# Routing work of a token group placed one step earlier in attention, with the base of the places added on TensorE

## The diff under test

In step FINAL, GpSimd does gates, fill, places and the first copy right after `lower` of tile 0, and the other seven copies later in the same step. ScalarE takes the exponential of the gates at the end of step FOLLOW, VectorE inverts in tile 0 of step FINAL. The base is put into the ranks in PSUM by one product of a row of ones with the row of bases, and ScalarE's copy then writes places and the new base together; VectorE's two additions (`put`) go, in the expert stage too. In steps 3, 5 and 7 the division of tile 2 of the batch before stands between mask and sink of tile 1.

```diff
+        places_base = sb("places_base", [P, (GN + 1) * E])
+        place, base = places_base[:, 0:GN * E].rearrange("p (t e) -> p t e", t=GN), places_base[:, GN * E:]
+        one_row = sb("one_row", [P, P])
...
         def rank(pe, k):
-            if k == 0:
-                pe.wait_ge(route_set, 3)
+            if k:
+                pe.wait_ge(ranked, k)
+            else:
+                pe.wait_ge(route_set, 4)
+                pe.wait_ge(based, 1)
-            pe.matmul(ps_route[:, 0:GN * E], earlier[:], picks, start=True, stop=False, skip_group_check=True)
+            pe.matmul(ps_route[:, 0:(GN + 1) * E].rearrange("p (t e) -> p t e", e=E), one_row[0:1, :], wide(base[0:1, :], GN + 1),
+                      start=True, stop=False, skip_group_check=True)
+            pe.matmul(ps_route[:, 0:GN * E], earlier[:], picks, start=False, stop=False, skip_group_check=True)
...
         def ranks_copy(act, k):
             act.wait_ge(rank_done, k + 1)
-            act.wait_ge(based, k + 1)
-            act.copy(ranks[:], ps_route[:, 0:(GN + 1) * E]).then_inc(ranked, 1)
-        def put(dve, k):
-            dve.wait_ge(ranked, k + 1)
-            dve.wait_ge(based, k + 1)
-            dve.tensor_tensor(place[:], ranks[:, 0:GN * E].rearrange("p (t e) -> p t e", t=GN), wide(base[:], GN), ALU.add).then_inc(placed, 1)
-            dve.wait_ge(placed, k + 1)
-            dve.tensor_tensor(base[:], base[:], ranks[:, GN * E:(GN + 1) * E], ALU.add).then_inc(based, 1)
+            if k:
+                act.wait_ge(rt_step, ROUTE * k)
+            if k > 1:
+                act.wait_ge(handed, HAND * (k - 2) + 1)
+            act.copy(places_base[:], ps_route[:, 0:(GN + 1) * E]).then_inc(ranked, 1)
...
 # ScalarE, body(b)
-                    if b in FINAL:
-                        odds_by_table(act, FINAL[b])
                     if not last:
                         xT_copy(b + 1)
...
                     if b in FOLLOW:
                         ranks_copy(act, FOLLOW[b])
+                        odds_by_table(act, FOLLOW[b])
...
 # GpSimd, body(b)
                     lower(b, 0)
+                    if b in FINAL:
+                        gates(pool, FINAL[b])
+                        fill(pool, FINAL[b])
+                        places(pool, FINAL[b])
+                        scatter(pool, FINAL[b], COPIES[0:1])
                     if not last:
                         keys(b + 1, 0)
                     if b in BEGIN:
                         deviation2(pool, BEGIN[b])
-                    if b - 1 in FINAL:
-                        scatter(pool, FINAL[b - 1], COPIES[2:4])
                     lower(b, 1)
                     if b in FINAL:
-                        gates(pool, FINAL[b])
-                        fill(pool, FINAL[b])
-                    if b - 1 in FINAL:
-                        scatter(pool, FINAL[b - 1], COPIES[4:6])
+                        scatter(pool, FINAL[b], COPIES[1:3])
                     lower(b, 2)
                     if b == 1:
                         rsqrt(2)
-                    if b in FINAL:
-                        places(pool, FINAL[b])
-                    if b in FINAL and last:
-                        scatter(pool, FINAL[b], COPIES[0:2])
                     if not last:
                         bias_add(b + 1)
+                    if b in FINAL:
+                        scatter(pool, FINAL[b], COPIES[3:5])
                     lower(b, 3)
                     if not last:
                         keys(b + 1, 1)
                     if b in FINAL:
-                        scatter(pool, FINAL[b], COPIES[2:8] if last else COPIES[0:2])
-                    if b - 1 in FINAL:
-                        scatter(pool, FINAL[b - 1], COPIES[6:8])
+                        scatter(pool, FINAL[b], COPIES[5:8])
...
 # VectorE, body(b), after mask_scores(b, s)
+                        routing = b in BEGIN or b in FINAL
+                        if s == 1 and routing:
+                            finish(b - 1, 2, False)
+                            if b in BEGIN:
+                                variance2(dve, BEGIN[b])
                         sink_zeros(b, s)
-                        routing = b in BEGIN or b in FINAL
...
                         find_lowest(b, s)
                         if s == 0 and b > 1:
+                            if b in FINAL:
+                                invert(dve, FINAL[b])
                             residual(b - 2)
                             batch_stats(dve, b - 2)
-                            if routing:
-                                finish(b - 1, 2, False)
-                            if b in BEGIN:
-                                variance2(dve, BEGIN[b])
-                        if s == 1 and b in FINAL:
-                            invert(dve, FINAL[b])
-                            put(dve, FINAL[b])
...
 # VectorE, routing(u) of the expert stage
-                    if u in (3, 36):
-                        put(dve, k)
```

More of the change, by code:

```diff
@@ L163, in flamingo_block @@
         share = sb("share", [P, GN, TOP])
-        base = sb("base", [P, E])
-        place = sb("place", [P, GN, E])
-        ranks = sb("ranks", [P, (GN + 1) * E])
+        places_base = sb("places_base", [P, (GN + 1) * E])
+        place, base = places_base[:, 0:GN * E].rearrange("p (t e) -> p t e", t=GN), places_base[:, GN * E:]
+        one_row = sb("one_row", [P, P])
         put_f = sb("put_f", [P, GN, TOP])
@@ L268, in flamingo_block @@
         compared, inverted = sem("compared"), sem("inverted")
-        rank_done, ranked, placed, based = sem("rank_done"), sem("ranked"), sem("placed"), sem("based")
+        rank_done, ranked, based = sem("rank_done"), sem("ranked"), sem("based")
         handed = sem("handed")
@@ L453, in ranks_copy @@
             act.wait_ge(rank_done, k + 1)
-            act.wait_ge(based, k + 1)
-            act.copy(ranks[:], ps_route[:, 0:(GN + 1) * E]).then_inc(ranked, 1)
-        def put(dve, k):
-            dve.wait_ge(ranked, k + 1)
-            dve.wait_ge(based, k + 1)
-            dve.tensor_tensor(place[:], ranks[:, 0:GN * E].rearrange("p (t e) -> p t e", t=GN), wide(base[:], GN), ALU.add).then_inc(placed, 1)
-            dve.wait_ge(placed, k + 1)
-            dve.tensor_tensor(base[:], base[:], ranks[:, GN * E:(GN + 1) * E], ALU.add).then_inc(based, 1)
+            if k:
[3 more added lines that the diff above has]
+            act.copy(places_base[:], ps_route[:, 0:(GN + 1) * E]).then_inc(ranked, 1)
         def places(pool, k):
             r = ROUTE * k
-            pool.wait_ge(placed, k + 1)
+            pool.wait_ge(ranked, k + 1)
             pool.wait_ge(rt_step, r + 18)
-            pool.tensor_tensor(each[:], pick[:], place[:].unsqueeze(2).to_broadcast([P, GN, TOP, E]), ALU.mult).then_inc(rt_step, 1)
+            pool.tensor_tensor(each[:], pick[:], place.unsqueeze(2).to_broadcast([P, GN, TOP, E]), ALU.mult).then_inc(rt_step, 1)
             pool.wait_ge(rt_step, r + 19)
@@ L495, in hand_out @@
             at = HAND * i
-            dve.wait_ge(based, i + 3)
-            dve.scalar_tensor_tensor(out=count[:], in0=base[:], scalar=1.0 - TILE, in1=first_row,
+            dve.wait_ge(ranked, i + 2)
+            dve.scalar_tensor_tensor(out=count[:], in0=base, scalar=1.0 - TILE, in1=first_row,
                                      op0=ALU.add, op1=ALU.subtract).then_inc(handed, 1)
@@ L545, in rest_count @@
             at = HAND * EARLY
-            dve.wait_ge(based, NG + 1)
+            dve.wait_ge(ranked, NG)
             for i, short in enumerate((HALF, 0)):
-                dve.scalar_tensor_tensor(out=count_two[:, i], in0=base[:], scalar=-float(short), in1=first_row,
+                dve.scalar_tensor_tensor(out=count_two[:, i], in0=base, scalar=-float(short), in1=first_row,
                                          op0=ALU.add, op1=ALU.subtract).then_inc(handed, 1)
@@ L904, in _ @@
                 pool.memset(ones[:], 1.0).then_inc(route_set, 1)
+                pool.memset(one_row[:], 1.0).then_inc(route_set, 1)
                 pool.tensor_copy(earlier[:], earlier_in).then_inc(route_set, 1)
@@ L1067, in _ @@
                 dve.memset(taken, 0.0).then_inc(route_set, 1)
-                dve.tensor_copy(base[:], first_row).then_inc(based, 1)
+                dve.tensor_copy(base, first_row).then_inc(based, 1)
                 for b in range(2, B):
```

## The program it belongs to

```python
x = x + tanh(g_xattn[0]) * attention(layernorm(x), ctx, mask, wq, wk, wv, wo)   # softmax over 77 keys
xf = layernorm(x).reshape(T, d)                  # T = 2048 tokens
probs = softmax(xf @ router_w + router_b)        # 4 experts
top_p, top_i = top_k(probs, 2)
top_p = top_p / sum(top_p)
gates = zeros((T, 4)).at[arange(T)[:, None], top_i].add(top_p)
h = silu(einsum('td,edf->etf', xf, w1)) * einsum('td,edf->etf', xf, w3)
out = einsum('te,etd->td', gates, einsum('etf,efd->etd', h, w2))
x = x + tanh(g_ffn[0]) * out
```

## The kernel as it stood

| what | before |
|---|---|
| median of 3 runs | 536.32 us |
| time of the profiled execution | 537.76 us |
| its span | 536.0 us |
| TensorE (PE) busy | 490.5 us, 92% |
| GpSimd (POOL) busy | 378.2 us, 71% |
| VectorE (DVE) busy | 366.1 us, 68% |
| ScalarE (ACT) busy | 304.3 us, 57% |

### Profiler output for the unedited kernel

One profiled execution on the slowest core, in us unless ns is written; L12 is line 12 of the kernel. 1 busy time (PEld: TensorE's weight loads), 2 busy tenths in 40 slices (PEclk: granted clock), 3 DMA queues, 4 the chain that ended last, 5 costly groups with the idle time before them and its releaser, 6 DMA issues.

```text
span 536.0 us, 11521 instructions
## 1 busy us (share of the span) xinstructions
PE 490.5 (92%) x3658; PEld 444.4 (83%) x3658; DVE 366.1 (68%) x811; ACT 304.3 (57%) x724; POOL 378.2 (71%) x341
## 2 busy tenths in 40 slices
PE   8999998998977999899989898999999999999882
PEld 6556776776756899899979798899999999999771
DVE  2578888999895367867788898866656665664220
ACT  3025556555434266677555555576767676767550
POOL 1435666358767088899777898887787778879991
PEclk9969999999988799999999999999999999999997
DMA  9999882001112200122211122211211121111111
GB/s 271 355 394 408 347 321 97 21 20 42 42 40 102 59 22 31 32 57 42 47 30 31 22 64 48 50 32 31 42 21 30 31 40 20 20 24 29 21 13 18
DMA packets 32393, 45.14 MB, mean 84 GB/s; under 512 B 9709, under 2 KB 28781, under 8 KB 32109
## 3 DMA queue, kind: packets, MB, share of 16 engines
q1 hardware_dynamic: 24807, 34.66, 18.9%
q0 software_dynamic: 6576, 8.92, 9.7%
q10 hardware_dynamic: 960, 0.94, 0.7%
HBM read 33.50 MB, written 21.82 MB: 103 GB/s over the span
## 4 chain that ended last, share of the span: by engine, by line
PE 37%; DVE 13%; POOL 7%; issue 4%; ACT 2%; DVEq 1%; POOLq 0%; ACTq 0%
PE ps_gu L1723 23%; PE ps_y L1740 11%; POOL w_lo L1514 5%; DVE w_lo L1577 3%; DVE hid_lo L1586 2%; DVE ps_gu L1582 2%; PE ps_gu L1769 1%; POOL out_x L1523 1%; ACT hid_hi L1431 1%; PE ps_x L1710 1%; DVE y_out L1605 1%; DVE used_two L602 1%; DVEq L1339 1%; PE ps_y L1780 1%; DVE total L413 1%
## 5 line engine op out<-in xcount | busy, mean ns | idle before, releaser
L1514 POOL TENSOR_TENSOR w_lo<-w,w_hi 128x512 fp32r<-128x512 f32 x152 | 210.1, 1439 | 62.8 <-ACT w_hi L1410 62.1
L1723 PE MATMUL ps_gu<-xt_hi,w_hi 128*128 128x256 f32 x512 | 147.2, 288 | 1.0 <-POOL w_lo L1514 0.7
L1723 PE MATMUL ps_gu<-xt_lo,w_hi 128*128 128x256 f32 x512 | 144.1, 281 | 0.0
L1723 PE MATMUL ps_gu<-xt_hi,w_lo 128*128 128x256 f32 x512 | 144.0, 281 | 0.0
L1410 ACT CAST w_hi<-w 128x512 fp32r x152 | 94.5, 623 | 9.6 <-issue 9.4
L1723 PEld LDWEIGHTS ps_gu<-xt_hi,w_hi 128*128 128x128 f32 x512 | 96.5, 188 | 2.7 <-POOL w_lo L1514 2.6
L1424 ACT ACTIVATE act_g<-ps_gu 128x256 f32<-128x256 f32 (+1 forms) x152 | 56.2, 370 | 71.0 <-PE ps_gu L1723 55.0
L1723 PEld LDWEIGHTS ps_gu<-xt_hi,w_lo 128*128 128x128 f32 x512 | 96.3, 188 | 0.0
L1723 PEld LDWEIGHTS ps_gu<-xt_lo,w_hi 128*128 128x128 f32 x512 | 96.3, 188 | 0.0
L1582 DVE TENSOR_TENSOR ps_gu<-act_g,ps_gu 128x256 f32<-128x256 f32 x128 | 54.4, 425 | 43.7 <-ACT act_g L1424 40.7
L1740 PE MATMUL ps_y<-w_hi,hid_hi 128*128 128x256 f32 x256 | 73.4, 287 | 8.3 <-DVE hid_lo L1586 8.0
(11 more groups left out here) (210 smaller groups left out, 883.0 us busy)
## 6 DMA issues: line engine op xcount, KB each, us to landing
grouped<-in_pad SPq DMA_DIRECT2D x1, 10296.0 KB
w<-in_L_ffn_w SPq DMA_DIRECT2D x8, 1024.0 KB, 12.6
w2s<-in_L_ffn_w SPq DMA_DIRECT2D x4, 1024.0 KB, 13.7
xg<-grouped SPq DMA_DIRECT2D x16, 256.0 KB, 2.7
out_x<-xall SPq DMA_DIRECT2D x8, 256.0 KB
xall<-in_x SPq DMA_DIRECT2D x1, 1024.0 KB, 13.3
xall<-in_x SPq DMA_DIRECT2D x1, 768.0 KB, 7.5
ctxT<-in_ctx_t SPq DMA_DIRECT2D x2, 308.0 KB, 5.2
```

What stands on the lines that cost most here:

```text
L1514: pool.tensor_tensor(w_lo[:, f % NB], unit_weights(e, f), w_hi[:, f % NB].bitcast(F32), ALU.subtract).then_inc(w_lo_done, 1)
L1723: mm = pe.matmul(ps_gu[f % NB][:, m, 0:n], lhs, rhs[:, a, c, 0:n], start=(k == 0), stop=(k % (3 * DC) == 3 * DC - 1), skip_group_check=True)
```

## Measured

The edit cost 0.99% of the run time.

The kernel became slower: 542.87 us against 537.48 us (medians of 16 runs each), a ratio of 1.0099 with a 95% interval of 1.0073 to 1.0124. That is 5.4 us. The profiled execution took 543.49 us with a span of 541.7 us, 5.7 us more than the span before.

What follows compares the result with a forecast made beforehand. It took the routed steps to be bound by a chain of waits, ScalarE behind GpSimd behind VectorE. Adding 2 us, 0.5 us and little in the expert stage, it wrote 536.3 + 2.3 = 538.6 us, 8 in 10 between 533.0 and 542.5.

Steps and rivals of the forecast that it cites:

- Where the kernel is bound: Routed attention steps: GpSimd's lowering sits in the loop; in step 5 tile 1's lowering would begin some 4.3 us later.
- step 7 to begin about 2 us late: Attention: GpSimd's delays in step 5, partly given back in step 6, would make step 7 start about 2 us late.
- The ordering operation: Step 6, VectorE: an operation that took 3.18 us behind a busy GpSimd should fall to some 0.2 us.
- The last step: Step 7: the same packing delays tile 1 by 3 us more, and tile 3, ahead of the tail, by about 0.5.
- little in the expert stage: Expert stage: little change, no size given, as TensorE sets the pace at the units concerned and `put` was beside it.
- The gain of VectorE's removed additions: Steps 5 and 7: taking both additions of `put` off VectorE saves 1.12 and an estimated 0.2 us, some 2.7 in all.

## Looking back

### Why the direction was right and the size was not

The main cause of the measured outcome is GpSimd's new order in steps 5 and 7. With it alone put back, and everything else of the change kept, the kernel took 537.33 us against 542.87 us (ratio to the kernel before 1.0009 instead of 1.0099). The forecast was 2.3 us more than the kernel before, though its own terms add up to 2.5; measured were 5.4 us more. It also started from 536.3 us, the median of 3 runs, where 16 runs gave 537.48 us.

What the parts of the kernel took in the profiles, in microseconds:

| kernel | steps 5 and 6 | step 7 to the last residual | expert stage |
|---|---|---|---|
| before | 37.6 | 36.6 | 348.9 |
| changed | 42.4 | 34.6 | 353.3 |
| changed, GpSimd's order put back | 36.2 | 38.1 | 351.8 |
| changed, only the copies spread as before | 37.4 | 37.7 | 352.5 |
| before, with the product of a row alone | 35.8 | 36.6 | 350.7 |

**Where the kernel is bound: right.** The prediction said that GpSimd's lowering of a tile sits in the loop in the routed steps, and that gates, places and a copy ahead of tile 1 would delay it by 4.3 us. With 3.1 us of gates, fill and places and one copy ahead of tile 1, the lowering came 9.45 us after that of tile 0 instead of 4.75: a delay of 4.7 us.

**The first step that failed: "step 7 to begin about 2 us late".** The prediction took most of GpSimd's delay to be hidden or given back by step 6. Counted from the start of step 5, step 7 began 4.8 us late (42.4 instead of 37.6 us). All three profiles of kernels with this order show 42.0 to 42.4 us, the four with the old order 35.8 to 37.6, so this is no accident of one profile. VectorE waited 6.09 us for the attended values, 1.36 for the turned ones and 1.08 for the next scores, because ScalarE's copies queue behind the late exponential and TensorE's products behind those. TensorE's clock, which the prediction left out, was at 1.2 GHz for 6.8 us behind this wait. The ordering operation did shrink from 3.18 to 0.17 us, as forecast, and step 6 gave back 1.9 us.

**The last step: wrong sign.** The prediction added 0.5 us for step 7, at the lowering of tile 3; in the profile the step was 2.0 us shorter instead. Tile 3 was lowered 19.4 instead of 17.6 us after the step's start, but what follows it took 15.2 instead of 19.0 us: the kernel before still ran at 1.2 GHz from 175 to 180 us there, the changed one at 2.4. The two errors cancel by luck: from the start of step 5 to the last residual the profiles show 74.16 and 76.93 us, 2.8 us against a forecast of 2.5.

**The second step that failed: "little in the expert stage".** The forecast of 538.6 us ended with attention. In the profiles the expert stage took 353.27 us instead of 348.85, 4.4 us more, with the same work but for two additions. The kernel with GpSimd's order put back tells which part goes with the order. Three parts make up the 4.4 us:

- 0.4 us in the first units, which every kernel with the row product shows.
- 1.8 us in units 34 to 36, where the granted clock was at 1.2 GHz for 3.5 us. With the order put back it stayed at 2.4 GHz, and these units lost 0.3 us.
- 2.2 us in units 46 to 54. The clock was at 1.2 GHz here too, but it does not explain the loss: with the order put back it stayed at 2.4 GHz and the same units lost the same 2.2 us.

The kernel with the order put back also gained 1.1 us in units 30 to 32, which the changed kernel did not. So at the start of the last unit the changed kernel stands 2.6 us behind it within this stage, 1.5 us of it in units 34 to 36. That is what the new order costs there, in these two profiles.

Ahead of the lower clock TensorE had idled in both kernels alike: in three stretches of 2 us, from 268.4 us on before and from 270.2 us on after, it was busy 1.11, 0.90 and 1.71 us before and 1.06, 0.95 and 1.67 us after. The change did not make that pause. The Trainium skill, "TensorE: Matmul & The Clock Gate", in Part 1 says that the throttled clock is the default and that activity releases it. In attention the trace agrees: TensorE was busy 1.59 of 5 us from 120 us on and ran at 0.60 of its clock in the 5 us behind. In the expert stage equal pauses had unequal ends, so there a pause alone does not forecast it.

**How much of the 5.4 us goes with the clock.** Granted clock and time go together over the runs. Of the 42 runs of the kernel before that ran beside the experiments, the 20 with a mean granted clock of 0.972 to 0.976 took 536.3 us in the mean; the three of the changed kernel in this range took 540.1 us. So some 3.8 us is loss at an equal clock, and the rest, an estimated 1.6 us, goes with the lower clock: the median clock was 0.966 in the changed kernel, 0.973 before. With only three runs on one side the split is rough. The kernel with all eight copies packed behind tile 1, whose attention was the longest at 87.5 us, had 0.962 and 546.89 us.

**Which part of the order costs.** By the medians both do. With the eight copies spread as before but gates and places still ahead of tile 1, the kernel took 540.22 us (1.0054, interval 1.0020 to 1.0087). With the copies packed, gates and places behind tile 1 and three copies directly after them, it took 546.89 us (1.0171), more than with them ahead of it. So it isn't a matter of tile 1: eight copies of 1.3 us in one step cost time at both placings that were tried, and 8 us of routing work behind tile 1 cost most.

**The gain of VectorE's removed additions: not in the total.** The forecast counted 2.7 us for them on VectorE. With the product of a row alone, and no additions, the kernel took 537.30 us (1.0012, interval 0.9987 to 1.0037). In its profile steps 5 and 6 were 1.8 us shorter and the expert stage 1.8 us longer; that the one pays for the other in every run is not shown. The division's new place between mask and sink is worth nothing measurable either: with it put back, the changed kernel took 542.13 us (1.0088).

**What stays open.** All profiles of kernels with the row product show an expert stage of 350.7 to 353.3 us against 348.85 us before, yet three of these kernels equal the kernel before in the median. Why the additions' removal should slow units 46 to 54 is not shown: two idle additions in their place took that loss away in the kernel with GpSimd's old order, where another of 1.5 us came in units 8 to 14 at a lower clock, and changed nothing in the one with the new order. Nor is it known why the clock fell in units 34 to 36 with one order and not with the other. There is one profile of each kernel, so how often its falls of the clock come is open.

### What to carry to other kernels

Side work on an engine that a pipelined loop passes once per tile is best dealt out in small pieces between the tiles: here two copies of 1.3 us at a time, spread over steps 5 and 6, left the time at that of the kernel before, and eight in step 5 did not. Before moving such work "one step earlier", sum the engine's whole step: here it took GpSimd 24 us, the gaps of its copies included, to get through a step that had lasted 15. Operations removed from a nearly full VectorE were no gain in the total here. And a stall in one stage can cost more behind it through TensorE's clock: compare runs at an equal granted clock, and compare a suspect stretch with a second kernel in which the clock did not fall, before putting its loss down to the clock.

### What the runs showed of the hardware

A small VectorE operation with its inputs in SBUF stood still until GpSimd paused, over more than one GpSimd instruction. In the kernel before the ordering operation on 128x16 elements began at 138.36 and took 3.18 us, to 141.54, while GpSimd ran almost without a gap (its timeline, kernel before):

```profile
138.06 0.96 POOL L487 DMA_INDIRECT grouped<-shared,place_at  x1 [0.30 <-issue]
139.05 1.23 POOL L850 TENSOR_TENSOR score<-score,lowest 128x616 f32<-128x616 f32 x1
140.22 1.27 POOL L844 TENSOR_TENSOR xall<-xall,row_in 128x512 f32<-128x512 f32 x1
```

The same operation took 0.17 us with GpSimd idle beside it. The Trainium skill, "SBUF — State Buffer", section "SBUF: two separate sides", calls the port pair of the two engines an exclusive lock, held for one whole instruction, which a VectorE operation with two SBUF inputs needs too when GpSimd's instruction reads SBUF. The traces agree that the loser stands still; here it did not get in between two instructions of GpSimd either, and the measurement decides.

Which operation is caught turns on small shifts. In the kernel with the product alone VectorE's `w_lo` began 0.36 us after a copy of GpSimd and took 2.53 us; before, it began 0.29 us after and took 0.68. Its timeline, product alone:

```profile
305.00 2.53 DVE L1576 TENSOR_TENSOR w_lo<-w2s,w_hi 128x512 fp32r<-128x512 f32 x1
...
310.19 2.05 DVE L592 SCALAR_TENSOR_TENSOR slot_start<-start_no,begin_two,small 128x7 int32<-128x7 f32 x1
```

A second surprise is how far one profile can lie from another of like code: the two kernels with the product and GpSimd's old order, with and without the idle additions, have the same code in attention, and it took 77.62 and 75.24 us. Differences of 2 us between single profiles are not evidence by themselves; what is said of whole kernels above rests on the medians.
